# Two attention heads at a time on 64-row halves of TensorE's array, with the banks handed out by a table

**Profiler page.** How to read it: one execution, slowest core, us unless ns; L and a number is a source line. 1 busy time by engine, 2 the same in 40 slices (tenths; PEclk the granted TensorE clock), 3 DMA queues, 4 the chain that set the end, 5 groups by cost and what they waited for, 6 DMA issues and landing times. The chain is left out here.

```text
span 8609.7 us, 106564 instructions
## 1 busy us (share of the span) xinstructions
PE 6802.5 (79%) x34801; PEld 4135.8 (48%) x34801; DVE 5002.5 (58%) x10002; ACT 3311.5 (38%) x7077; POOL 1058.6 (12%) x820
## 2 busy tenths in 40 slices
PE   6888888888878888888888888888888888888512
PEld 4555455555445555454555554455554445555300
DVE  5556556555655655565565556555565655555677
ACT  2443343344434334434433443443444344344300
POOL 2101111110111111011111101111110111111000
PEclk8888898899889889888989898988898888888755
DMA  3122212212221221222122122112112211221203
GB/s 86 32 55 53 50 36 53 54 32 55 53 52 34 53 52 34 55 53 51 35 52 54 32 55 53 46 37 55 49 38 55 53 42 42 55 48 39 74 29 137
DMA packets 265696, 435.19 MB, mean 51 GB/s; under 512 B 27168, under 2 KB 96288, under 8 KB 264480
## 3 DMA queue, kind: packets, MB, share of 16 engines
q1 hardware_dynamic: 248096, 409.76, 20.7%
q10 hardware_dynamic: 16896, 16.78, 0.6%
HBM read 254.46 MB, written 167.77 MB: 49 GB/s over the span
## 5 line engine op out<-in xcount | busy, mean ns | idle before, releaser
L689 DVE TENSOR_REDUCE neg_max<-ring 128x1 f32<-128x512 f32 (+2 forms) x4096 | 2129.7, 581 | 837.3 <-PE ring L938 416.6
L554 ACT ACTIVATE probs<-ring 128x512 f32<-128x512 f32 (+3 forms) x4096 | 1807.8, 528 | 751.2 <-PE ring L952 397.3
L935 PE MATMUL ring<-k_stack,q_stack 126*128 126x512 f32 (+2 forms) x4096 | 1507.2, 471 | 309.7 <-DMA k_stack<-qk_dram 272.1
L935 PEld LDWEIGHTS ring<-k_stack,q_stack 126*128 126x128 f32 x4096 | 882.2, 224 | 927.8 <-issue 459.8
L949 PE MATMUL ring<-q_stack,k_stack 128*128 128x512 f32 (+3 forms) x4096 | 1274.7, 417 | 7.9 <-DMA q_stack<-comp_lo 3.0
L976 PE MATMUL ring<-xt,wf 128*128 128x512 f32 x2048 | 1032.7, 642 | 186.2 <-issue 151.9
L965 PE MATMUL o_bank<-probs,values 128*32 128x512 f32 (+3 forms) x8192 | 925.4, 527 | 20.0 <-ACT probs L554 16.6
L949 PEld LDWEIGHTS ring<-q_stack,k_stack 128*128 128x128 f32 x4096 | 791.3, 200 | 282.0 <-issue 160.0
L470 POOL TENSOR_TENSOR rstd<-var_eps,half_neg 128x4 f32<-128x4 f32 x128 | 130.2, 1017 | 6325.4 <-DVE var_eps L647 6325.4
L518 ACT ACTIVATE ring<-ring 128x512 f32<-128x512 f32 x512 | 298.2, 582 | 1351.3 <-PE ring L976 1350.3
L905 PE MATMUL ring<-xt_hi,wh 128*128 128x512 f32 (+1 forms) x1152 | 538.3, 467 | 201.3 <-DVE xt_lo L658 201.3
(11 more groups left out here) (173 smaller groups left out, 8999.4 us busy)
## 6 DMA issues: line engine op xcount, KB each, us to landing
qk_dram<-qk SPq DMA_DIRECT2D x256, 512.0 KB, 3.4
q_stack<-qk_dram SPq DMA_DIRECT2D x768, 128.0 KB, 4.3
k_stack<-qk_dram SPq DMA_DIRECT2D x384, 256.0 KB, 6.7
x_in<-in_x ACTq DMA_DIRECT2D x32, 512.0 KB, 3.5
out<-xr SPq DMA_DIRECT2D x32, 512.0 KB, 2.9
tiles<-out SPq DMA_DIRECT2D x32, 512.0 KB, 8.0
out<-tiles SPq DMA_DIRECT2D x32, 512.0 KB, 7.8
piw<-in_piw_t SPq DMA_DIRECT2D x16, 512.0 KB, 4.8
```

Of the source, the lines that this page charges most:

```text
L554: nc.scalar.activation(probs[:, n % 2, j, q0:S], bank(use)[:, q0:S], ACT.Exp, scale=SCALE)\
L689: nc.vector.tensor_reduce(neg_max[:, hf, hh // 4, qt, hh % 4:hh % 4 + 1], bank(use)[:, 0:keys], AX.X, ALU.max, negate=True).then_inc(freed ...
L935: last = nc.tensor.matmul(bank(use)[:, 0:keys], q_stack[0:SHIFT, hf, hh, qt * P:(qt + 1) * P], k_stack[0:SHIFT, hf, hh // 2, 0:keys], star ...
```

**Old kernel.**

- median of 3 runs: 8647.86 us (8611.29 to 8653.99)
- span of the profiled execution: 8609.7 us
- busy in the span: PE, PEld: 6802.5 us (79%), 4135.8 us (48%)
- busy in the span: DVE, ACT, POOL: 5002.5 us (58%), 3311.5 us (38%), 1058.6 us (12%)
- score matmuls, L935 and L949, x4096 each: 1507.2 and 1274.7 us busy
- mask matmuls, L938 and L952, x2048 each: 507.9 and 455.2 us busy
- weighing matmuls, L965, x8192: 925.4 us busy
- maxima on DVE, L689, x4096; exponentials on ACT, L554, x4096: 2129.7 and 1807.8 us busy
- units of the causal layer in one sequence (1082 to 1131 us): PE busy 47.33 of 49.00 us, DVE 25.40, ACT 28.82, granted clock 1.00
- opening of the causal layer (1071.6 to 1082 us): PE busy 10.40 of 10.40 us, DVE 7.58, granted clock 0.67
- opening of the second attention (1217 to 1232 us): PE busy 13.46 of 15.00 us, DVE 15.00, granted clock 0.83

**Reference program.**

```python
scores = jnp.einsum('bhqd,bhkd->bhqk', q, k) * scale        # 16 heads of 16 channels, 512 x 512
scores = jnp.where(causal[None, None], -jnp.inf, scores)    # first layer only
attn = jax.nn.softmax(scores, axis=-1)
out = jnp.einsum('bhqk,bhkd->bhqd', attn, v)
...
qkv = x @ Wqkv + bqkv                                       # second layer, with no mask
...
scores = jnp.einsum('bhqd,bhkd->bhqk', q, k) * scale
attn = jax.nn.softmax(scores, axis=-1)
out = jnp.einsum('bhqk,bhkd->bhqd', attn, v)
```

**Change tried.** The heads of a pair no longer share the rows of the array: one has rows 0 to 49 and the other rows 64 to 113 (48 rows of parts and 2 of maxima), both in the query and in the key stack, with no zeros between. Two matmuls on these two halves write two neighbouring banks, and the mask matmuls over the whole array follow for both. One VectorE reduction takes the maxima of both banks, and one ScalarE activation the exponentials of both. A use of the ring is then one or two banks wide; a table computed beforehand places it, and a pair that would run over the seventh bank begins again at the first. TensorE signals all fills on one semaphore, and waits on one count for each of the two readers. The maxima are split into a high and a low part by VectorE before they are transposed, not after. The key stack is written by six transfers of half the size rather than three, and its maxima rows by two for the two sides.

```diff
-M0_AT = 3
+M0_AT = 1
 M_AT = 1
-LEAD = 16
-PER_UNIT = 4
+LEAD = 8
+PER_UNIT = 2
...
-    s = [("s", hf, hh, qt) for hf in range(2) for hh in range(HH) for qt in range(TT)]
-    group = 4 * TT
+    s = [("s", hf, pr, qt) for hf in range(2) for pr in range(PAIRS) for qt in range(TT)]
+    group = 2 * TT
...
-        items += [("t", *u, j) for j in range(4)]
+        items += [("t", *u, jp) for jp in range(2)]
...
+def width_of(use):
+    return 2 if kind_of(use) in ("s", "t") else 1
...
+PLACE = {}
+_at = 0
+for _u in RING:
+    if _at + width_of(_u) > BANKS:
+        _at = 0
+    PLACE[_u] = _at
+    _at = (_at + width_of(_u)) % BANKS
...
+READ_BY = {who: [u for u in RING if reader_of(u) == who] for who in ("act", "dve")}
+RANK = {u: n for of in READ_BY.values() for n, u in enumerate(of)}
+
+
+def banks_of(use):
+    return range(PLACE[use], PLACE[use] + width_of(use))
+
+
+def before(use):
+
+    found = {}
+    for k in banks_of(use):
+        n = USE[use] - 1
+        while k not in banks_of(RING[n % len(RING)]):
+            n -= 1
+        last = RING[n % len(RING)]
+        who, turn = reader_of(last), n // len(RING)
+        found[who] = max(found.get(who, (-9, 0)), (turn, RANK[last]))
+    return found
...
-        q_stack = sb("q_stack", [P, 2, HH, S], F32R)
-        k_stack = sb("k_stack", [P, 2, HH // 2, S], F32R)
+        q_stack = sb("q_stack", [P, 2, PAIRS, S], F32R)
+        k_stack = sb("k_stack", [P, 2, PAIRS, S], F32R)
...
-        neg_max = sb("neg_max", [P, 2, 2, TT, 4])
-        max_hi, max_lo = comp_hi[0:4, :], comp_lo[0:4, :]
+        neg_max = sb("neg_max", [P, 2, 2, TT, 2, 2])
+        max_parts = sb("max_parts", [P, 2, TT, 2, 2, 2], F32R)
+        max_rows_sb = comp_hi[0:8, :]
...
-        bank_free = [signal(f"bank_free{n}", ROUNDS[n]) for n in range(BANKS)]
+        ring_read = {who: signal(f"ring_read_{who}", len(of), 1, len(of)) for who, of in READ_BY.items()}
+        emitted = {who: 0 for who in READ_BY}
...
+        def pair(use):
+            return ring[:, PLACE[use]:PLACE[use] + 2, :]
...
+            for who, (turn, rank) in before(use).items():
+                wait_for(pe, ring_read[who], b, turn * ring_read[who].per + rank + 1)
...
-                    for blk, kq in enumerate((0, 0, 1)):
-                        for par in range(2):
-                            r0 = blk * 2 * HD + par * HD
-                            sp.dma_start(
-                                q_stack[r0:r0 + HD, hf, :, :].rearrange("c (r p) t -> c p r t", p=2)[:, par].bitcast(F32),
-                                qk_dram[hf, kq].rearrange("(r p c) t -> p c r t", p=2, c=HD)[par])\
+                    for blk, part in enumerate((0, 0, 1)):
+                        for side in range(2):
+                            r0 = side * SIDE + blk * HD
+                            sp.dma_start(q_stack[r0:r0 + HD, hf, :, :].bitcast(F32),
+                                         qk_dram[hf, part].rearrange("(r p c) t -> p c r t", p=2, c=HD)[side])\
                                 .then_inc(stacked[hf].sem, SEM_DMA)
                     wait_for(sp, k_stored, b, n + 1)
-                    for blk, kk in enumerate((2, 3, 2)):
-                        r0 = blk * 2 * HD
-                        sp.dma_start(k_stack[r0:r0 + 2 * HD, hf, :, :].bitcast(F32),
-                                     qk_dram[hf, kk].rearrange("(r q) t -> q r t", q=2 * HD))\
-                            .then_inc(stacked[hf].sem, SEM_DMA)
+                    for blk, part in enumerate((2, 3, 2)):
+                        for side in range(2):
+                            r0 = side * SIDE + blk * HD
+                            sp.dma_start(k_stack[r0:r0 + HD, hf, :, :].bitcast(F32),
+                                         qk_dram[hf, part].rearrange("(r p c) t -> p c r t", p=2, c=HD)[side])\
+                                .then_inc(stacked[hf].sem, SEM_DMA)
...
-                    for n, part in enumerate((max_hi, max_lo)):
-                        sp.dma_start(q_stack[SHIFT + n:SHIFT + n + 1, hf, 4 * g:4 * g + 4, :].bitcast(F32),
-                                     part.bitcast(F32)).then_inc(max_rows.sem, SEM_DMA)
+                    for side in range(2):
+                        r0 = side * SIDE + PARTS
+                        sp.dma_start(q_stack[r0:r0 + 2, hf, 2 * g:2 * g + 2, :].bitcast(F32),
+                                     max_rows_sb[4 * side:4 * side + 4, :].bitcast(F32)).then_inc(max_rows.sem, SEM_DMA)
...
-                            nc.scalar.activation(max_hi, bank(use)[0:4, :], ACT.Copy)\
-                                .then_inc(max_hi_made.sem, 1)
+                            nc.scalar.activation(max_rows_sb, bank(use)[0:8, :], ACT.Copy).then_inc(freed(use), 1)
...
-                            nc.scalar.activation(probs[:, n % 2, j, q0:S], bank(use)[:, q0:S], ACT.Exp, scale=SCALE)\
-                                .then_inc(freed(use), 1)
+                            nc.scalar.activation(probs[:, n % 2, 2 * jp:2 * jp + 2, q0:S], pair(use)[:, :, q0:S], ACT.Exp,
+                                                 scale=SCALE).then_inc(freed(use), 1)
...
-                            nc.vector.tensor_reduce(neg_max[:, hf, hh // 4, qt, hh % 4:hh % 4 + 1], bank(use)[:, 0:keys], AX.X, ALU.max,
+                            nc.vector.tensor_reduce(neg_max[:, hf, g, qt, :, at], pair(use)[:, :, 0:keys], AX.X, ALU.max,
                                                     negate=True).then_inc(freed(use), 1)
-                        elif kind == "m":
-                            use = (layer, "m", *i)
-
-                            wait_for(dve, max_hi_made, b, 4 * layer + 2 * i[0] + i[1] + 1)
-                            nc.vector.tensor_tensor(max_lo, bank(use)[0:4, :], max_hi.bitcast(F32),
-                                                    ALU.subtract).then_inc(freed(use), 1)
+                            if at == 1 and qt == TT - 1:
+                                wait_read(dve, b, use)
+                                raw = neg_max[:, hf, g, :, :, :]
+                                hi, lo = max_parts[:, n % 2, :, :, 0, :], max_parts[:, n % 2, :, :, 1, :]
+                                if n >= 2:
+                                    wait_full(dve, b, ((n - 2) // 4, "m", (n - 2) // 2 % 2, n % 2))
+                                nc.vector.tensor_copy(hi, raw).then_inc(max_hi_made.sem, 1)
+                                wait_for(dve, max_hi_made, b, n + 1)
+                                nc.vector.tensor_tensor(lo, raw, hi.bitcast(F32), ALU.subtract).then_inc(max_lo_made.sem, 1)
...
-                def scores(layer, hf, hh, qt):
+                def scores(layer, hf, pr, qt):
 
                     causal = layer == 0
-                    use = (layer, "s", hf, hh, qt)
+                    use = (layer, "s", hf, pr, qt)
                     keys = (qt + 1) * P if causal else S
                     wait_free(pe, b, use)
-                    last = nc.tensor.matmul(bank(use)[:, 0:keys], q_stack[0:SHIFT, hf, hh, qt * P:(qt + 1) * P],
-                                            k_stack[0:SHIFT, hf, hh // 2, 0:keys], start=True, stop=not causal)
+                    for side in range(2):
+                        r = slice(side * SIDE, side * SIDE + PARTS)
+                        last = nc.tensor.matmul(pair(use)[:, side, 0:keys], q_stack[r, hf, pr, qt * P:(qt + 1) * P],
+                                                k_stack[r, hf, pr, 0:keys], start=True, stop=not causal)
                     if causal:
-                        last = nc.tensor.matmul(bank(use)[:, qt * P:keys], identb[:, :], mask_q[:, :],
-                                                start=False, stop=True)
+                        for side in range(2):
+                            last = nc.tensor.matmul(pair(use)[:, side, qt * P:keys], identb[:, :], mask_q[:, :],
+                                                    start=False, stop=True)
                     last.then_inc(filled(use), 1)
 
-                def scores_t(layer, hf, g, kt, j):
+                def scores_t(layer, hf, g, kt, jp):
 
                     causal = layer == 0
-                    use = (layer, "t", hf, g, kt, j)
-                    hh = 4 * g + j
+                    use = (layer, "t", hf, g, kt, jp)
                     q0 = span(causal, kt)
+                    pr = 2 * g + jp
                     wait_free(pe, b, use)
-                    last = nc.tensor.matmul(bank(use)[:, q0:S], k_stack[:, hf, hh // 2, kt * P:(kt + 1) * P],
-                                            q_stack[:, hf, hh, q0:S], start=True, stop=not causal)
+                    for side in range(2):
+                        r = slice(side * SIDE, side * SIDE + SHIFTED)
+                        last = nc.tensor.matmul(pair(use)[:, side, q0:S], k_stack[r, hf, pr, kt * P:(kt + 1) * P],
+                                                q_stack[r, hf, pr, q0:S], start=True, stop=not causal)
```

(101 more changed lines are left out.)

5 lines of the change are left out of this document (4 added, 1 removed).

**After the run.** The edit cost 8.2% of the run time.

The changed kernel takes 9347.16 us (median; 9302.3 to 9357.63) against 8637.82 us for the kernel before: a ratio of 1.0822, interval 1.0802 to 1.0842. One sequence (from the first causal score to the next sequence's) takes 272.8 us against 251.5, and 32 times 21.3 us, 682 us, is nearly the whole difference.

The account below looks back on a forecast made before the run. TensorE's instruction stream was taken to set the time where the change acts; gains of 2.5, 2.5, 0.7 and 0.5 us less 2 us gave about 4 us a sequence, 128 us over 32 sequences: 8520 us, range 8240 to 8780.

Parts of the forecast that it names:

- about 2.5 us had been forecast for the causal units: Causal layer's units: 0.1 to 0.3 us won per unit, about 2.5 us over twelve units.
- Two switches a pair, 0.24 us: Causal layer: two switches between mask and weighing mode per pair, 0.16 us each against 0.04, cost 0.24 us.
- what the second stream saves: Causal layer: the second score stream takes 0.2 to 0.3 us now; the switches eat most of that.
- Seven banks hold three pairs, so a new chain of 3.06 us sets the pace of the second attention: Layer without mask: a slot's fill, read, handover, refill and weighing take 3.06 us a unit against 3.05: nearly nothing won.
- The term for the refill: Chain in the layer without mask: filling the slot with the second transposed pair takes 0.27 us, after 0.1 for handover.
- 16 reads a layer lose a fixed cost, with faster fills at the low clock 2.5 us won: Opening stage: 16 reads a layer each lose some 0.09 us; with faster fills, about 2.5 us won over both layers.
- Exponentials in the last four units, 0.7 us won: Last four units: exponentials win 0.7 us a sequence.
- More stacking transfers and extra waits, 2 us lost: Set against the gains: more stacking transfers and extra waits cost 2 us a sequence.
- The case against it: Halves don't overlap or switches drain longer: 0.5 us more in 24 units, about 8900 us; slower given 0.24.

**Why the kernel got slower, and which step of the prediction failed.**

**The main cause is TensorE's clock in the causal layer.** In the stretch from the first transposed score to the last score of the causal attention, the granted clock fell from 1.00 to 0.59 on average (0.50 is 1.2 GHz), and the stretch grew from 24.8 to 35.9 us a sequence; the end of that layer grew by 2.6 us more, at 0.90 instead of 1.00. These 13.7 us are 64% of the 21.3 us that each sequence lost. A unit here is four transposed scores, eight weighing matmuls and four scores of the first kind.

**How much is the clock and how much is other work.** The third to the eighth of the causal units take 18.44 us in the kernel before. In the changed kernel they take 18.45 us in the four sequences where the granted clock was 1.00 there, 30.05 us at 0.50, and 27.0 us on average. So what these six units lost, 8.6 us a sequence, is all clock. It also means that the change won nothing there at an equal clock, where about 2.5 us had been forecast for the causal units: at 2.4 GHz a pair of 512 columns with its masks takes 0.64 us against 0.73 for two heads before, but a pair of 128 columns takes 0.47 us against 0.38. The first two units were never seen at 1.00 in the changed kernel, so their 3.0 us more can't be divided in the same way.

**What took the clock away, and what gave it back.** The two halves stream together, so the array's streaming time for scores is about halved. The time around it didn't shrink with it: a trip from the halves to the full array and back (0.20 us a pair at 2.4 GHz), and waits for banks. The granted clock can be followed through each of the 32 causal layers, from the first transposed score on:

| kernel | low clock in the units | how long it lasted |
|---|---|---|
| before | 1 of 32 sequences | 3.4 us |
| changed | 32 of 32 | 6.8 us in four, 27.3 to 61.4 us in 28 |
| masks on the halves, no mode change between scores and masks | 32 of 32 | 3.4 to 10.2 us in 29, 23.9 us in three |
| full-array masks issued twice, every mode change left in | 0 of 32 | |
| full-array scores, ring and pairs as changed | 0 of 32 | |
| no masks and no mode change around them | 32 of 32 | 6.8 to 37.5 us; in 15 it fell a second time |

In the changed kernel the fall stands where the opening passes into the units, within 2.0 us after the first transposed score in 29 sequences; in the other three the clock had never risen in the opening. Two things can be read from the table. The fall comes with less work on TensorE and not with the mode changes: with the masks doubled and every mode change left in there is none, and with the mode changes between scores and masks removed it still comes every time. The return is where the mode changes tell: without them around the masks the clock is back after 10.2 us at most in 29 sequences, with them after 27.3 us or more in 28. That this is due to the mode changes themselves, and not to something else that came with the four masks on halves, is likely but not shown. And once the clock was back, in four sequences of the changed kernel, the same units with all their mode changes kept it to their end. So what decides is open beyond this, and no run tried how the chip weighs a matmul on 48 of 128 rows.

The profile's busy column doesn't tell it: it says 39.00 of 39.00 us at a clock of 0.51, and in the last 3 us before the first transposed score it is 0.96 on average in the kernel with halves and single banks, which was at the low clock in the units of all 32 sequences, and 0.79 in the one with full-array scores, which never was. The page "TensorE: Matmul & The Clock Gate" of the Trainium skill (What's actually happening) says that the throttled clock is the default and that activity releases it. The runs in which more work kept the clock agree with the direction, but a TensorE that the profile calls fully busy stayed at 1.2 GHz for some 40 us, so activity must not be read as that column.

**"Two switches a pair, 0.24 us": about right; what the second stream saves was put too high.** The drains measured 0.20 us at 2.4 GHz, by moving the masks to the halves (0.26 to 0.17 us on the way out, 0.21 to 0.10 on the way back). The forecast set 0.2 to 0.3 us a pair against them as saved; the trace of before has a 128-column score followed by its mask after 0.15 us, so a short pair had only that to save, and lost. The 0.04 us with which masks otherwise follow stands in no row of the prediction; the trace of before has it (mask at 1097.99, next score at 1098.03). The page "TensorEngine Tiling (Array Packing)" of the Trainium skill (Key Properties) says that a change of tiling mode drains TensorE, and the trace agrees. At 1.2 GHz the stretch with no masks took 26.6 us in a sequence and the changed kernel's 39.0 us, both at a clock of about 0.50: masks and mode changes together cost 12.4 us there.

**"Seven banks hold three pairs, so a new chain of 3.06 us sets the pace of the second attention": right in kind, 0.18 us short.** The forecast was a slot's way through fill, read, refill and weighing. Measured 3.24 us: fill to read 0.54, read 1.18, handover 0.10, refill and passage to the weighing 0.43, weighing 0.99. The term for the refill was put at 0.27, the pace of pairs in a row; alone and followed by a mode change it takes 0.43. In place of nearly nothing won, each unit lost 0.19 us against the 3.05 before, which over eight units comes near the 1.6 us by which that stretch grew. The chain costs: with single banks on the same halves the unit took 2.70 us, and with full-array scores the pairs lengthened the stretch from 27.7 to 30.9 us. Also, the prediction counted twelve units with scores in a layer. Of the 16 units only the first eight have them, as half of the scores stands in the opening; the last eight have none, not the last four.

**"16 reads a layer lose a fixed cost, with faster fills at the low clock 2.5 us won": wrong in sign.** The openings, where 32 scores run ahead of the first unit, grew by 0.8 and 1.8 us. VectorE's reads did get shorter, by 0.06 us a pair (2129.7 to 2013.1 us over 2048 pairs) where some 0.09 was forecast. But the clock in the openings fell from 0.77 to 0.67 and from 0.84 to 0.63. With full-array scores under the same pairs of banks the clock was 0.85 and 0.83, and the causal opening was 2.2 us shorter than before, so the forecast gain is there when the scores are not on halves; the second opening was still 0.8 us longer. Why the clock is lower in the openings was not tried by itself; in the windows of the second one, TensorE is busy 14.40 of 19.00 us against 15.56 of 17.10 before.

**"Exponentials in the last four units, 0.7 us won": partly.** The end of the second attention, where no scores of the first kind are left, got 0.4 us shorter (19.9 to 19.5).

**"More stacking transfers and extra waits, 2 us lost": less than half of what it was.** The waits for the stacks grew by 2.0 and 2.5 us a sequence. With the stacks of before, three transfers for the keys instead of six, the growth was 0.4 and -0.1 us. These 4.5 us are a fifth of the loss.

**The failed step.** The prediction put the causal units at about 2.5 us won, out of durations read at a granted clock of 1.00 and taken to hold after the change. They took 11.1 us more, at a mean clock of 0.59. The case against it was put as the halves not overlapping or longer drains, 8900 us; the halves overlap (four scores in 0.57 us instead of 1.03) and the drains were sized about right. That TensorE could lose its clock was not among the cases, and it was worth more than all terms of the sum together: a forecast of 4 us won a sequence met 21.3 us lost.

**What to carry to other kernels.**

Before halving TensorE's streaming time where something else (drains, readers, a ring's waits) fills the rest, price the stage at 1.2 GHz as well: matmul work that is made smaller without making the stage shorter can come back as a lower clock and cost more than it saved (here 30.05 us instead of 18.45 for the same six units). If a packed mode must be mixed with full-array matmuls in every step, try the small ones in the packed mode too; here that alone took the loss from 8.2% to 1.8%. And packing two results into neighbouring banks turns a ring of seven slots into one of three, so follow one slot through fill, read and the next blocks of the in-order engine before counting on it.

**What the runs showed of the hardware that was not expected.**

- More work made the kernel faster: with every mask matmul issued twice it took 1.0520 of before against 1.0822, and the granted clock of the causal units went from 0.59 to 1.00.
- A stretch of 39.00 us with PE busy for 39.00 us ran at a granted clock of 0.51. The busy column doesn't tell whether the clock will be granted.
- Removing the mode changes did not stop the clock from falling, it shortened the low stretch: mostly 3.4 to 10.2 us instead of 27.3 to 61.4 us.
- Two matmuls of 48 or 50 rows on the two halves, with 512 columns each, issue at a pace of 0.28 us a pair (0.57 us for two pairs), against 0.26 us for one full-array matmul (1.03 us for four).
